# A graph network's first feed-forward: its end and the next layer's node rows in one stage, expert biases at the eviction

**Profiler page.** How to read it: one execution, slowest core, us unless ns; L and a number is a source line. 1 busy time by engine, 2 the same in 40 slices (tenths; PEclk the granted TensorE clock), 3 DMA queues, 4 the chain that set the end, 5 groups by cost and what they waited for, 6 DMA issues and landing times. The chain is left out here.

```text
span 6350.7 us, 62482 instructions
## 1 busy us (share of the span) xinstructions
PE 4473.9 (70%) x17114; PEld 2665.0 (42%) x17114; DVE 2786.1 (44%) x6353; ACT 1761.4 (28%) x4039; POOL 2421.8 (38%) x2837
## 2 busy tenths in 40 slices
PE   1111323348899999999998887577777776997794
PEld 0010101124544544544544365455555555664462
DVE  7994000023354344353223124544444447777435
ACT  4331000000100000000000312345455546997121
POOL 3787777720000000000001013666666664886024
PEclk9999655579899999999999887788888887998697
DMA  8700122137332222221322233566666663776323
GB/s 353 291 1 25 58 75 75 58 118 254 130 123 85 87 98 85 97 91 69 114 99 86 94 117 99 162 197 200 200 201 198 199 202 122 242 243 215 114 63 107
DMA packets 381089, 865.15 MB, mean 136 GB/s; under 512 B 87346, under 2 KB 187732, under 8 KB 353369
## 3 DMA queue, kind: packets, MB, share of 16 engines
q1 hardware_dynamic: 250281, 686.15, 30.8%
q0 software_dynamic: 76816, 147.75, 9.0%
q10 hardware_dynamic: 53664, 27.26, 1.5%
HBM read 576.84 MB, written 284.11 MB: 136 GB/s over the span
## 5 line engine op out<-in xcount | busy, mean ns | idle before, releaser
L1110 PE MATMUL PS<-mem 128*128 128x512 f32 (+1 forms) x3500 | 1465.2, 575 | 387.9 <-issue 255.9
L1110 PEld LDWEIGHTS PS<-mem 128*128 128x128 f32 x3500 | 655.3, 201 | 1173.0 <-issue 1035.0
L1990 POOL DMA_INDIRECT mem<-gat_rows,mem x832 | 814.2, 979 | 463.8 <-issue 441.6
L1291 POOL TENSOR_TENSOR mem<-mem 128x256 f32<-128x256 f32 x25 | 20.2, 842 | 2137.4 <-DMA mem<-x 2137.4
L581 POOL DMA_INDIRECT adjacency_more<-mem x526 | 544.6, 1035 | 171.0 <-issue 171.0
L2098 DVE TENSOR_TENSOR mem<-mem,PS 128x512 f32<-128x512 f32 x416 | 285.6, 687 | 645.4 <-ACT mem L2071 484.3
L1176 ACT ACTIVATE mem<-PS 128x512 f32<-128x512 f32 (+1 forms) x35 | 19.1, 545 | 1912.9 <-PE PS L1110 1355.2
L2033 PE MATMUL PS<-mem 128*128 128x256 bf16 x2496 | 428.5, 305 | 169.3 <-issue 143.3
L2401 PE MATMUL PS<-mem 128*128 128x264 f32 x1660 | 461.3, 407 | 7.9 <-DVE mem L2352 3.6
L1220 DVE COPY mem<-PS 128x512 f32<-128x512 f32 (+1 forms) x35 | 21.9, 625 | 951.7 <-PE PS L1110 649.3
L262 PE MATMUL PS<-mem 106*128 106x106 f32 (+4 forms) x446 | 102.0, 373 | 477.4 <-DVE mem L393 303.4
(11 more groups left out here) (405 smaller groups left out, 7070.9 us busy)
## 6 DMA issues: line engine op xcount, KB each, us to landing
mem<-adjacency SPq DMA_DIRECT2D x150, 1280.0 KB
gathered_rows<-mem SPq DMA_DIRECT2D x416, 264.0 KB
mem<-gathered_rows SPq DMA_DIRECT2D x208, 528.0 KB, 4.5
adjacency<-mem SPq DMA_DIRECT2D x56, 800.0 KB, 20.8
adjacency_more<-mem SPq DMA_DIRECT2D x56, 800.0 KB
mem<-adjacency_more SPq DMA_DIRECT2D x30, 1280.0 KB
adjacency<-mem SPq DMA_DIRECT2D x30, 1280.0 KB
mem<-edge_slots ACTq DMA_DIRECT2D x26, 1024.0 KB
```

Of the source, the lines that this page charges most:

```text
L1110: ins = t.matmul(PS[:, f, 0:n], lhsT=h[:, b, f * 128:(f + 1) * 128], rhs=m.pan[i % NPAN][:, j, 0:n], start=(b == 0), stop=(b == NB - 1))
L1990: g.indirect_dma_start(m.Dg[i % RING][:, k, j, :], None, HD[:, :], bass.IndirectOffsetOnAxis(ap=L.idxD[:, c:c + 1], axis=0)).then_inc(s[f" ...
```

**Timings so far.**

| | before |
|---|---|
| time, median of 3 runs | 6366.73 us (6354.01 to 6389.20) |
| profiled execution, its own time | 6352.31 us |
| span of the profile | 6350.7 us |
| TensorE (PE) busy | 4473.9 us, 70% |
| VectorE (DVE) busy | 2786.1 us, 44% |
| ScalarE (ACT) busy | 1761.4 us, 28% |
| GpSimd (POOL) busy | 2421.8 us, 38% |
| mean granted TensorE clock | 0.866 |

**Computes.**

```python
# 3125 nodes x 256; layer 0 is a gated graph network and a feed-forward, layer 1 a graph attention and a feed-forward
def ffn0(x):                                  # x: normalised rows
    H = gelu(x @ W1 + b1)                     # 1024 wide
    probs = softmax(H @ Wg + bg)              # 8 experts
    assign = argmax(probs)
    # each row takes its own expert only:
    return probs[assign] * (H @ Wd[assign] + bd[assign])
x = x + ffn0(layernorm(x))
# start of the graph attention:
h = einsum('ni,hio->nho', layernorm(x), W)    # 8 heads x 32
# its edge logits need, for every node, h and linear terms of it,
# among them sum over d of a5 * h * h (by hs * hd written through differences)
```

**Patch.** The experts' bias is broadcast to all partitions and added by VectorE when a tile is evicted, so the products that built it per block, and ScalarE's copies for them, go. The join between the experts and the nodes goes: gathering back, adding, normalising and the nodes' rows run block by block in one stage. Normalisation statistics are finished in groups of five blocks, all 25 normalisations are on ScalarE, which also squares the rows (GpSimd did both multiplies before). Distances between the engines' blocks grow, with four row buffers instead of two and six PSUM banks instead of two. The penalty rows (`PEN`) are loaded late, and the layer's coefficients are computed among the expert tiles.

```diff
 def experts_vector(...):
-            v.tensor_copy(m.og[j % 2], PS[:, 4 + j % 2, 0:256]).then_inc(s["og"].sem, 1)
-    for b in range(NB):
-        v.wait_ge(*s["bd_ps"](b + 1))
-        v.tensor_tensor(h.X[:, b, :], h.X[:, b, :], PS[:, 7, 0:256], ALU.add).then_inc(s["bd"].sem, 1)
-        v.wait_ge(*s["bd"](b + 1))
-        v.wait_ge(*s[f"yg{b % NYG}"](16 * (b // NYG + 1)))
-        v.scalar_tensor_tensor(h.X[0:n, b, :], m.yg[b % NYG][0:n], h.pmx[0:n, b:b + 1], h.X[0:n, b, :], ...)
+            if j % 8 == 0:
+                v.reg_load(regs, m.eo[0:1, j:j + 8])
+            e = v.snap(regs[j % 8], min_val=0, max_val=7 * 8)
+            v.tensor_tensor(m.og[j % 2], PS[:, 4 + j % 2, 0:256], nd.bd[:, bass.ds(e * 32, 256)], ALU.add)...
+        if i == 4:
+            nodes_coefficients(v, nd, ns, st)
 def experts_tensor(...):      # and the matching copies in experts_scalar
-    for b in range(NB):
-        t.transpose(PS[0:8, 6, 0:128], h.gt[:, b, :], cn.ident).then_inc(s["gt_ps"].sem, 1)
-        ...
-        t.matmul(PS[:, 7, 0:256], lhsT=h.gT[0:8], rhs=h.bd[0:8], start=True, stop=True)...
 def nodes_sync(...):          # PEN's 16 loads, before the stores until now
     for b in range(NB):
         q.wait_ge(*s["logits"](2 * b + 2))
         q.dma_start(HD[b * 128:(b + 1) * 128, :], m.HB[:, b, 8:272])...
+        if b == NB - ROWS_AT:
+            q.wait_ge(*s["x_new"](NB))
+            for r in range(16):
+                q.dma_start(m.PEN[8 * r:8 * r + 8, :], row.unsqueeze(0).partition_broadcast(8))...
+NU = 4
+NBANK = 6
+ROWS_AT, REST_AT, LOW_AT = 10, 14, 17
+GATHERS_AHEAD = 12
 def nodes_tensor(...):        # transposes of block i, products of block i - 2 (i - 1 before), banks b % NBANK
 def nodes_scalar(c, m, s, PS, epsc):
+    deviations(0)             # Sqrt of five blocks' variances
+    for i in range(NB + 10):
+        if i < NB:
+            c.wait_ge(*s["nb"](i // 5 + 1))
+            c.activation(m.Y[:, i, :], m.X[:, i, :], ACT.Identity, bias=..., scale=...)...
+        ...                   # copy of yT, block i - 1
+        if 3 <= i <= NB + 2:
+            b = i - 3
+            c.activation(m.HB[:, b, 8:264], PS[:, b % NBANK, 0:256], ACT.Copy)...
+            c.activation(m.u1[b % NU], PS[:, b % NBANK, 0:256], ACT.Square)...
+        ...                   # high part of block i - 7, middle part of block i - 10
+        if i % 5 == 4 and i + 1 < NB:
+            deviations(i // 5 + 1)
 def nodes_gpsimd(...):
-        g.tensor_tensor(m.u1[r], row, m.av5[:, 4, :], ALU.mult)...
-        g.tensor_tensor(m.u1[r], m.u1[r], row, ALU.mult)...
+    for b in range(NB + GATHERS_AHEAD):
+        if b < NB:
+            if b >= NYG:      # NYG = 5
+                g.wait_ge(*s["x_new"](b - NYG + 1))
+            g.indirect_dma_start(m.yg[b][0:n], None, YS0[:, :], ...)...
+        if b >= GATHERS_AHEAD:
+            k = b - GATHERS_AHEAD
+            g.wait_ge(*s["square"](k + 1))
+            g.tensor_tensor(u, u, m.a5h, ALU.mult).then_inc(s["fifth"].sem, 1)
 def nodes_vector(...):
-    ln_vector(v, m.ln, s, m.Y, m.X)
+    for i in range(NB + LOW_AT):
+        if i < NB:
+            v.wait_ge(*es[f"yg{i % NYG}"](16 * (i // NYG + 1)))
+            v.scalar_tensor_tensor(x, m.yg[i][0:n], h.pmx[0:n, i:i + 1], x, ALU.mult, ALU.add)...
+            v.bn_stats(...)   # waits for the sum, bn_aggr waits for the statistics
+            v.bn_aggr(...)
+        if i % 5 == 0 and 5 <= i <= NB:
+            ...               # reciprocal and -mean / deviation of five blocks, behind ScalarE's Sqrt
+        if i >= LOW_AT:
+            ...               # low part of block i - 17
+        if ROWS_AT <= i < NB + ROWS_AT:
+            ...               # sum per head and the two logit terms of block i - 10
+        if REST_AT <= i < NB + REST_AT:
+            ...               # rest of block i - 14 behind its high part
 def program(nc, a, out):
+        nodes_weights(q, a, nd, ns)          # biases and weights, at the experts' start
         ...
-        join([es["x_new"](NB)])
```

More of the change, by code:

```diff
@@ L1448, in hidden_memory @@
     m.yT = [ar.mk(2, 512) for _ in range(2)]
-    m.gt = ar.mk(NB, 8)
     m.lgt = ar.mk(NB, 8)
@@ L1455, in hidden_memory @@
     m.pmx, m.psm = mm[:, 0, :], mm[:, 1, :]
-    m.gT = ar.mk(128)
     m.ln = ln_memory(ar)
@@ L1466, in hidden_memory @@
     m.bg = ar.mk(8)
-    m.bd = ar.mk(256)
     m.gl = gl
     return m
-HIDDEN = {"w": 80, "wd": 128, "ln_step": NB + 1, "ln_var": NB, "ln_sd": 1, "ln_nb": 1, "y_v": 15, "y_a": 10,
+HIDDEN = {"w": 64, "wd": 128, "ln_step": NB + 1, "ln_var": NB, "ln_sd": 1, "ln_nb": 1, "y_v": 15, "y_a": 10,
           "yt_ps": NB, "yt": NB, "hh_ps": 8 * NG, "hh": 8 * NG, "gl_ps": NG, "gl": NG, "rows_ps": 2 * NB,
@@ L1483, in hidden_weights @@
     q.dma_start(m.bg, spread(a["bg"])).then_inc(s["w"].sem, 16)
-    q.dma_start(m.bd[0:8], a["bd"]).then_inc(s["w"].sem, 16)
 def hidden_sync(q, a, m, s, HR):
@@ L1512, in hidden_tensor @@
         t.wait_ge(*s["yt"](blocks_of(q)[-1] + 1))
-        t.wait_ge(*s["w"](80))
+        t.wait_ge(*s["w"](64))
         for c in range(8):
@@ L1576, in hidden_vector @@
             v.tensor_copy(m.hrow[b % NH][:, 512:1024], PS[:, 3 + 2 * (b % 2), :]).then_inc(s["rows_v"].sem, 1)
-        v.wait_ge(*s["w"](80))
+        v.wait_ge(*s["w"](64))
         v.wait_ge(*s["lg_ps"](q + 1))
@@ L1607, in hidden_vector @@
     v.wait_ge(st.sem, st.n)
-    st.mark(v.tensor_tensor(m.gt, m.OH, over(m.pmx), ALU.mult))
-    v.wait_ge(st.sem, st.n)
     v.tensor_scalar(m.OH[:, 24, :], m.OH[:, 24, :], cn.tailc, None, ALU.mult).then_inc(s["oh"].sem, 1)
 NRG = 3
-NYG = 4
+NYG = 5
 def experts_memory(ar):
@@ L1631, in experts_memory @@
     m.og = [ar.mk(256) for _ in range(2)]
-    m.yg = [ar.mk(256) for _ in range(NYG)]
     return m
@@ L1637 @@
            "tr_ps": 2 * NT0, "cp_a": NT0, "cp_v": NT0, "mm": NT0, "og": NT0, "st0": 256, "st1": 256,
-           "gt_ps": NB, "gt_sb": NB, "bd_ps": NB, "bd": NB, "yz": 1, "yg0": 112, "yg1": 96, "yg2": 96, "yg3": 96,
-           "x_new": NB}
+           **{f"yg{i}": 16 * NB // NYG for i in range(NYG)}}
 def experts_sync(q, m, s, YS0):
@@ L1648, in experts_gpsimd @@
 def experts_gpsimd(g, m, cn, s, HR, YS0):
-    g.memset(m.yg[(NB - 1) % NYG], 0.0).then_inc(s["yz"].sem, 1)
     g.wait_ge(*s["tok"](1))
@@ L1697, in experts_tensor @@
             ins.then_inc(s["mm"].sem, 1)
-    t.wait_ge(*s["tok"](1))
-    for b in range(NB):
-        t.transpose(PS[0:8, 6, 0:128], h.gt[:, b, :], cn.ident).then_inc(s["gt_ps"].sem, 1)
[L1701 to L1704, removed]
 def experts_scalar(c, m, h, s, PS):
@@ L1713, in experts_scalar, with experts_vector @@
                      ACT.Copy).then_inc(s["cp_a"].sem, 1)
[L1714 to L1721, removed]
+def experts_vector(v, m, h, nd, cn, s, ns, st, PS, regs):
     route_vector(v, m.r, cn, s, st, PS, h.OH)
@@ L1743, in experts_vector @@
                 v.wait_ge(*s[f"st{j % 2}"](16 * (j // 2)))
-            v.tensor_copy(m.og[j % 2], PS[:, 4 + j % 2, 0:256]).then_inc(s["og"].sem, 1)
-    for b in range(NB):
-        n = rows_of(b)
-        v.wait_ge(*s["bd_ps"](b + 1))
-        v.tensor_tensor(h.X[:, b, :], h.X[:, b, :], PS[:, 7, 0:256], ALU.add).then_inc(s["bd"].sem, 1)
-        v.wait_ge(*s["bd"](b + 1))
-        v.wait_ge(*s[f"yg{b % NYG}"](16 * (b // NYG + 1)))
-        v.scalar_tensor_tensor(h.X[0:n, b, :], m.yg[b % NYG][0:n], h.pmx[0:n, b:b + 1], h.X[0:n, b, :],
-                               ALU.mult, ALU.add).then_inc(s["x_new"].sem, 1)
+            if j == 0:
+                v.wait_ge(*s["eo"](1))
+                v.wait_ge(*ns["bias"](16))
+            if j % 8 == 0:
+                v.reg_load(regs, m.eo[0:1, j:j + 8])
+            e = v.snap(regs[j % 8], min_val=0, max_val=7 * 8)
+            v.tensor_tensor(m.og[j % 2], PS[:, 4 + j % 2, 0:256], nd.bd[:, bass.ds(e * 32, 256)],
+                            ALU.add).then_inc(s["og"].sem, 1)
+        if i == 4:
+            nodes_coefficients(v, nd, ns, st)
 NROW = 264
@@ L1769, in lin_tiles, with nodes_memory @@
     return x[:, t % 52:t % 52 + n, t // 52, :]
-def nodes_memory(ar):
+def nodes_memory(ar, early):
     m = Box()
@@ L1775, in nodes_memory @@
     m.PEN = ar.mk(LROW + 2)
-    m.A = ar.mk(248)
-    m.a45 = ar.mk(4)
+    m.yg = [m.AT[:, 256 * b:256 * b + 256] for b in range(NB)]
+    m.bd = m.AT[:, 0:2048]
+    m.av5 = m.PEN[:, 0:1280].rearrange("p (a b) -> p a b", a=5)
+    m.u2 = m.PEN[:, 1280:1792].rearrange("p (a b) -> p a b", a=2)
     m.parts_top = ar.top
@@ L1782, in nodes_memory, with nodes_weights @@
     m.Y = ar.mk(NB, D)
+    m.yT = [ar.mk(2, 128) for _ in range(2)]
+    m.u1 = [ar.mk(256) for _ in range(NU)]
+    m.hq = ar.mk(8)
+    m.R = [ar.mk(NROW) for _ in range(NU)]
+    m.ln = ln_memory(ar)
+    top, ar.top = ar.top, early
     m.Wa = ar.mk(2, 272)
-    m.av5 = ar.mk(5, 256)
+    m.a5h = ar.mk(256)
+    m.a45 = ar.mk(4)
     m.msk = ar.mk(8)
[L1786 to L1801, removed]
+    m.A = ar.mk(248)
```

(157 more changed lines are left out.)

**Predicted.** VectorE was taken to bound the merged stage: 63 + 10 + 5 + 8 + 3 = 89 us against 139, about 50 saved; less 2 and 2 us of costs leaves 46, so 6367 - 46 = 6321 us, range 6300 to 6346.

**After the run.** Run time stayed within half a per cent, down by 0.26%.

The changed kernel takes 6352.36 us (median of 20 runs, 6332.74 to 6383.39), the kernel before 6368.34 (20 runs, 6350.02 to 6402.34): a ratio of 0.9974, 95% interval 0.9961 to 0.9986. It is faster by 0.26%, some 17 us (9 to 25 by the interval, 16.0 between the medians), where 46 us were forecast. The profiled execution took 6349.06 us, its span is 6347.8.

The account below looks back on a forecast made before the run.

Parts of the forecast that it names:

- Merging the stages pays about 50 us: Last expert tile to first edge gather: overlapping three stretches takes 89 us against 139, so about 50 us go.
- The 26 us set aside for gaps, filling and the join: Merged stage: 10 us for VectorE's gaps, 5 first gather's landing, 8 filling and draining, 3 stores and join.
- The late penalty-row loads cost 2 us: Merged stage: loading the penalty rows late may cost 2 us of the gain.
- ScalarE and VectorE, each in fixed order, would alternate: Merged stage: they alternate instead of overlapping, 147 us, 8 more than before, 6375 us; chance of slower 0.04.
- A clock that stays low would make TensorE the bound: Merged stage: with the clock at 0.50, TensorE's row work of some 50 us takes 80 or more; smaller gain.
- The bias at the eviction is free: Experts' products: bias at eviction costs nothing steady; register loads and coefficients there may cost 2 us.

**Why the direction was right and the size wrong.**

The main cause of the small gain is the load of the penalty rows, 16 transfers whose data VectorE first uses in the edge stage. The changed kernel issues them only behind the 16th of the 25 row stores, and they and the nine row stores queued behind them hold the edge stage back by about 42 us. With those loads left out the stretch from the first gather of the experts' results to the first edge gather takes 77.8 us, with them 120.0, in the kernel before 136.7. The kernel without them, whose result lacks the penalties, took 0.9915 of the time before (0.9885 to 0.9945), some 54 us less, where the changed kernel took 0.9974, some 17 us less.

**Merging the stages pays about 50 us: right, and somewhat more.** The forecast put the work under each other with VectorE as the bound, at 63 us busy, ScalarE 58 and GpSimd 44, and a stage of 89 us against 139, both counted from the last expert tile. The changed kernel's trace shows VectorE busy 62.05 us, ScalarE 51.30 and GpSimd 44.42 in a row phase of 76 us. Without the loads the stage is 80.4 us from the last expert tile, 58.8 less than before. The 26 us set aside for gaps, filling and the join came to about 17 beside VectorE's 63.5 in that run.

**The late penalty-row loads cost 2 us: this step failed.** They cost about 42; the 2 us were a guess without a size or a rate behind it. The loads bring 16 times 208 KB, 3.4 MB in all. In the kernel before their packets ran for 46 us, 74 GB/s, at the start of 86 us of computing, and lay under it. In the changed kernel they ran for 56 us, 61 GB/s, and started only 17 us before the row work ended; the edge stage waits for them and for the stores behind them. Three runs bear this out. Leaving them out takes 42 us off the stage. Issuing them late in the kernel before, with nothing else of the change in it, makes it 37 us slower (ratio 1.0059) and its stage 34.5 us longer. Loading the same rows in the same place with 16 partitions to a load instead of 8 gives 200 GB/s at a share of 0.92 and some 58 us under the kernel before (ratio 0.9909). The forecast's trace had what was needed: a DMA share of 0.56 at 107 GB/s in the stretch with the loads, and their sizes on the list of issues. The number of bytes was never divided by a rate; by that one it is 32 us.

The steps add up: 58.8 us won by the merge, less 42.2 for the loads and 1.1 for the experts' part (below), are 15.5, against 16.0 between the medians. That the merge won 9 us more than forecast hid a part of the miss; this was luck.

The halved DMA share comes from the shape of the loads: with 8 partitions to a load the trace has 8 of their packets in flight during 51 of the 56 us and a share of 0.50, with 16 partitions to a load 16 in flight during 15 of 16.5 us and a share of 0.92. The Trainium skill, page "DMA: Bandwidth & Descriptors", section "Rules for kernel authors", says that the slowest dimension of the access patterns (of those longer than 1) sets how many of the 16 DMA engines a transfer uses, and that a leading broadcast over fewer than 16 copies confines it to at most that many. This case's trace agrees with it. The share is only a part of the gain, though: one packet also took 2.07 us instead of 3.42. The reshaped loads read 16 rows at once instead of one row 8 times, and leave the 8 bytes at the end of each row to loads of their own; which of the two shortened the packets, no run tells.

**ScalarE and VectorE, each in fixed order, would alternate: not so.** The two were busy 113 us together in a phase of 76. ScalarE's first work waited until 3870.0, 9 us into the stage, for VectorE's statistics of five blocks; after that the longest single waits between them were 4.3 us for a group's deviations and 3.0 us for what VectorE makes of them. No run varied the distances between their blocks, so that these did it is not shown.

**A clock that stays low would make TensorE the bound: not so.** The granted clock was 0.77 in the row phase, that is, a mix of the levels of 1.2 and 2.4 GHz, after 1.00 in the experts' products; TensorE was busy 41 of 76 us. The forecast took TensorE's row work as some 50 us; the rows of the kernel before give 43.5 (3.64 and 39.84 in the two stretches of the rows).

**The bias at the eviction is free: right.** VectorE is busy 37 of 138 us in the experts' products, and TensorE 137.4. From the last addition ahead of the feed-forward (the end of GpSimd's residual additions) to the first gather of the experts' results the changed kernel takes 388.5 us and the kernel before 387.4.

An earlier start of all engines passes on to the end whole: with the loads left out, the edge gathers took 1270.7 us from first to last, against 1272.0 before. Freeing the gathers alone moved the wait instead: with the loads put behind the row stores and only VectorE waiting for them, the edge gathers started 42 us sooner, but VectorE's edge work began 32 us later, and the kernel took 0.9987 of the time before (0.9961 to 1.0013).

Parts outside the change differ too between the profiled executions. The first gather of the experts' results starts between 3850.8 and 3867.6 us in the four traces with the merge and at 3872.8 and 3875.2 in the two without. This is no gain of the merge: the residual additions, in code that the change leaves as it was, already end between 3462.6 and 3487.8 us, in the same order, and from there to that gather all six take 387.4 to 388.5 us. So the spans of the two profiled executions differ by only 2.9 us: the changed kernel reaches the stage 11.8 us earlier and is 16.7 faster in it, but its edge gathers take 22.4 longer (1294.4 against 1272.0) and the rest 3.1. That lag of the edge gathers is the open end: two kernels with the same edge code do not have it (1270.7 with the penalty-row loads left out, 1273.9 with them reshaped), and no run shows its cause or how often it comes. The 23 runs of the kernel before spread by 48 us, which is room for it.

**What to carry to other kernels.**

When stages are merged, list the transfers that the old stage hid, divide their bytes by the rate they showed, and compare with the phase that is left to hide them; a load issued late must be priced as if nothing covered it. Before short stores that release the next stage are put ahead of long loads on a queue, look at who needs the loads as well, or the wait only moves. A long load with few partitions in it is worth reshaping before it is moved.

**What the runs showed of the hardware.**

Loads of one 26 KB row to 8 partitions had 8 packets in flight and moved 3.4 MB in 56 us, 61 GB/s; in the 44 us in which only they and row stores ran, the DMA share was 0.50 and the rate 72 GB/s. Loads of 16 rows to 16 partitions had 16 packets in flight and moved the same total in 16.5 us, 207 GB/s; with the row stores, the share was 0.92 and the rate 200 GB/s over 24 us. The granted clock fell to 0.50 in the 44 us in which TensorE did nothing, and averaged 0.68 in the first 100 us of the edge stage.
